# A two-layer decoder on eight cores: expert gates written in place, GpSimd's products held until the routing is done

## What was changed

Gates are written straight to the place where the product will lie (`unweighted(c)`), and GpSimd multiplies them there in place; the ring of gates is gone, and the ring of up copies has six places where it had three. GpSimd makes no product before the routing is done (`comb_done`), and makes its low parts of the keys after products 3, 5, 8, 10, 13 and 15, where they came after 0, 2, 4, 8, 10 and 13. The key projections of TensorE and ScalarE move to chunks 0, 2, 8, 10, 13 and 15, the two folds from chunks 6 and 12 to 4 and 6. VectorE copies the turned routing weights at its chunk 5, not 7; TensorE still turns them at chunk 7. For even heads of the second layer's cross attention ScalarE copies the query ahead by one pair of tiles sooner.

```diff
--- before.py
+++ after.py
@@ -69,9 +69,10 @@
 XE = XD + 2
 XSHIFT = XD
 NQ, NA, NB, NM = 4, 2, 3, 3
-ROUTED, DOWN_LAG = 7, 9
-KEYS_IN_EXPERTS = [0, 2, 4, 8, 10, 13]
-FOLDS_IN_EXPERTS = [6, 12]
+COMBINED, ROUTED, DOWN_LAG = 5, 7, 9
+KEYS_IN_EXPERTS = [0, 2, 8, 10, 13, 15]
+LOWS_IN_EXPERTS = [3, 5, 8, 10, 13, 15]
+FOLDS_IN_EXPERTS = [4, 6]
 SIDE = 2
 
 IN_EXPERTS = sorted([(c, "keys", 8 + k) for k, c in enumerate(KEYS_IN_EXPERTS)] + [(c, "fold", 1 + k) for k, c in enumerate(FOLDS_IN_EXPERTS)])
@@ -278,7 +279,7 @@
         comb_t = sb("comb_t", [P, SEQ], F16)
 
         chunk = split(pr[:].rearrange("p a n -> p (a n)"), SEQ)
-        tnh, uc, ga, h2 = (chunk[:, 3 * k:3 * k + 3, :] for k in range(4))
+        tnh, uc, h2 = chunk[:, 0:3, :], chunk[:, 3:9, :], chunk[:, 9:12, :]
         h_last = qtmp[:, 0, 0:SEQ]
 
         def unweighted(c):
@@ -1361,9 +1362,11 @@
                 for c in range(EC + 1):
                     act.wait_ge(up_out, c + 1)
                     if c >= 3:
-                        act.wait_ge(multiplied, c - 2)
+                        act.wait_ge(gated, c - 2)
+                    if c >= 6:
+                        act.wait_ge(multiplied, c - 5)
                     fn(tnh[:, c % 3, :], bank(UP_BANK[c % 4], P, 0, SEQ), ACT.Tanh, scale=0.5 / UP)
-                    fn(uc[:, c % 3, :], bank(UP_BANK[c % 4], P, SEQ, SEQ), ACT.Copy, scale=0.5 / UP ** 2).then_inc(up_copied, 1)
+                    fn(uc[:, c % 6, :], bank(UP_BANK[c % 4], P, SEQ, SEQ), ACT.Copy, scale=0.5 / UP ** 2).then_inc(up_copied, 1)
                     if c in KEYS_IN_EXPERTS:
                         keys(8 + KEYS_IN_EXPERTS.index(c))
                     elif c in FOLDS_IN_EXPERTS:
@@ -1440,7 +1443,7 @@
                         cross_exps(h, p)
                         if h == 0 and p in (1, 2):
                             query(p + 1, MISC)
-                        elif h and p == (6 if h % 2 else 1) and h + 3 < XH:
+                        elif h and p == (6 if h % 2 else 0) and h + 3 < XH:
                             query(h + 3, MISC)
                         if p == 1 and h > 0:
                             averages_hi(h - 1)
@@ -1563,11 +1566,12 @@
             pool.wait_ge(normed.sem, normed.at(1, QT))
             keys(NPAIR)
 
+            pool.wait_ge(comb_done, 1)
             for c in range(EC + 1):
                 pool.wait_ge(gated, c + 1)
-                g_.tensor_tensor(unweighted(c), ga[:, c % 3, :], uc[:, c % 3, :], ALU.mult).then_inc(multiplied, 1)
-                if c in KEYS_IN_EXPERTS:
-                    keys(8 + KEYS_IN_EXPERTS.index(c))
+                g_.tensor_tensor(unweighted(c), unweighted(c), uc[:, c % 6, :], ALU.mult).then_inc(multiplied, 1)
+                if c in LOWS_IN_EXPERTS:
+                    keys(8 + LOWS_IN_EXPERTS.index(c))
             pool.wait_ge(pack2_in, 32)
             add = lambda to, a, b: g_.tensor_tensor(to, a, b, ALU.add)
             part = lambda n: bias[:, n * D:(n + 1) * D]
@@ -1922,9 +1926,7 @@
             def gate(c):
 
                 dve.wait_ge(up_copied, c + 1)
-                if c >= 3:
-                    dve.wait_ge(multiplied, c - 2)
-                stt(ga[:, c % 3, :], tnh[:, c % 3, :], 1.0, bank(UP_BANK[c % 4], P, 0, SEQ), ALU.add, ALU.mult).then_inc(gated, 1)
+                stt(unweighted(c), tnh[:, c % 3, :], 1.0, bank(UP_BANK[c % 4], P, 0, SEQ), ALU.add, ALU.mult).then_inc(gated, 1)
 
             def weigh(i):
 
@@ -1950,7 +1952,7 @@
                         gate(c)
                     for _ in range(4):
                         next(route, None)
-                    if c == ROUTED:
+                    if c == COMBINED:
                         dve.wait_ge(comb_out, 1)
                         v.tensor_copy(comb_t[0:2 * NE, :], bank(COMB_BANK[0], 2 * NE, 0, SEQ)).then_inc(comb_copied, 1)
                 query_weights()
```

## The program it belongs to

```python
# layer 0, experts (E=32 of width 64, top 8 by groups, plus a shared one)
scores = sigmoid(h @ gate_w.T)          # routing: groups, top 8, weights
combine = one_hot(top8) * weights * 2.5 # [tokens, 32]
g = silu(einsum('th,eih->tei', h, w_gate))
u = einsum('th,eih->tei', h, w_up)
routed = einsum('tei,ehi->th', g * u * combine[:, :, None], w_down)
shared = silu(h @ sh_gate.T) * (h @ sh_up.T) @ sh_down.T
# layer 1, cross attention, 12 heads of 64
q = (x @ Wq.T + bq); k = (ctx @ Wk.T + bk); v = (ctx @ Wv.T + bv)
x = x + softmax(q @ k.T / 8 + mask) @ v @ Wo.T + bo
```

## Baseline

| | |
|---|---|
| time, median of 3 | 257.4 us (256.58 to 260.79) |
| profiled execution, its own time | 256.88 us |
| its span, slowest core | 254.9 us (cores 252.7 to 254.9) |
| busy, share of the span | PE 92%, DVE 71%, ACT 59%, POOL 54% |
| routing, last operation (L1920) | starts at 70.66 us, 0.23 us |
| first and last product on GpSimd (L1568) | start at 62.4 and 86.8 us |
| PE busy in 66-68, 68-70, 70-72 us | 1.07, 1.55, 1.25 of 2.00 us |
| granted clock in 70-72, 72-74, 74-76 us | 0.76, 0.50, 0.88 |
| last weighing (L1938), norm's variance on DVE (L1643), inverse root on GpSimd (L1512) | start at 90.15, 92.84 and 93.20 us |

### Profiler output for the unedited kernel

How to read it: one execution, slowest core, us unless ns; L and a number is a source line. 1 busy time by engine, 2 the same in 40 slices (tenths; PEclk the granted TensorE clock), 3 DMA queues, 4 the chain that set the end, 5 groups by cost and what they waited for, 6 DMA issues and landing times.

```text
span 254.9 us, 5846 instructions; the slowest of 8 cores (252.7 to 254.9 us)
## 1 busy us (share of the span) xinstructions
PE 234.1 (92%) x2264; PEld 171.4 (67%) x2277; DVE 181.3 (71%) x429; ACT 150.3 (59%) x335; POOL 137.2 (54%) x168
## 2 busy tenths in 40 slices
PE   7799898998789999999989999999999999999980
PEld 4436644865568865456546887887887878898640
DVE  2899779966954665989579867766776776776344
ACT  2598765635577634377558656666575585657310
POOL 6054056844585883154297865756657556762111
PEclk9999999999979999999999999999999999999997
DMA  6999800000000003600000422430441342130000
GB/s 137 239 281 365 285 13 0 1 0 3 1 0 3 1 3 80 149 3 3 0 3 10 99 48 63 97 87 23 99 102 34 74 108 61 40 67 0 3 0 21
DMA packets 6377, 16.59 MB, mean 65 GB/s; under 512 B 1126, under 2 KB 2791, under 8 KB 5902
## 3 DMA queue, kind: packets, MB, share of 16 engines
q1 hardware_dynamic: 6350, 16.22, 24.6%
HBM read 8.36 MB, written 0.13 MB: 33 GB/s over the span
## 4 chain that ended last, share of the span: by engine, by line
PE 66%; DVE 14%; ACT 6%; issue 4%; DMA 4%; POOL 3%; SPq 1%; POOLq 0%; DVEq 0%; ACTq 0%
PE ps L1077 9%; PE ps L564 6%; PE ps L1063 6%; PE ps L1062 6%; PE ps L1032 5%; PE ps L1079 4%; DMA ct<-in_ctxT 4%; PE ps L1094 2%; DVE xmax L1982 2%; PE ps L954 2%; POOL pr_l L1480 2%; PE ps L688 1%; PE ps L682 1%; PE ps L642 1%; PE ps L653 1%
## 5 line engine op out<-in xcount | busy, mean ns | idle before, releaser
L1480 POOL TENSOR_TENSOR pr_l<-home 128x512 f16<-128x512 f32 x67 | 64.4, 970 | 37.2 <-ACT home L1412 36.4
L1412 ACT ACTIVATE home<-ps 128x512 f32<-128x512 f32 (+1 forms) x84 | 46.9, 566 | 28.2 <-PE ps L1063 26.5
L1982 DVE TENSOR_REDUCE xmax<-ps 128x1 f32<-128x512 f32 x72 | 47.9, 683 | 9.7 <-PE ps L1032 8.4
L1077 PE MATMUL ps<-c_tok,home 128*128 128x194 f16 (+1 forms) x312 | 49.7, 247 | 0.3 <-DVE pr_l L2043 0.2
L1079 PE MATMUL ps<-c_tok,pr_l 128*128 128x97 f16 (+1 forms) x312 | 46.1, 205 | 0.0
L1062 PE MATMUL ps<-home,wg 128*128 128x256 f16 (+1 forms) x156 | 39.0, 273 | 0.3 <-ACT raw_tok L1406 0.3
L564 PE MATMUL ps<-quiet 128*128 128x512 bf16 x109 | 30.8, 390 | 1.9 <-POOL quiet L1482 1.3
L1077 PEld LDWEIGHTS ps<-c_tok,home 128*128 128x128 bf16 (+1 forms) x312 | 30.3, 97 | 2.3 <-DVE pr_l L2043 0.8
L1079 PEld LDWEIGHTS ps<-c_tok,pr_l 128*128 128x128 f16 (+1 forms) x312 | 30.3, 97 | 1.0
L1063 PE MATMUL ps<-raw_tok,wu 66*128 66x256 f16 (+1 forms) x104 | 26.0, 273 | 0.0
L564 PEld LDWEIGHTS ps<-quiet 128*128 128x128 bf16 x122 | 11.8, 103 | 9.6 <-POOL quiet L1482 1.3
(11 more groups left out here) (333 smaller groups left out, 591.5 us busy)
## 6 DMA issues: line engine op xcount, KB each, us to landing
wg<-keys_h SPq DMA_DIRECT2D x6, 200.1 KB, 2.6
wg<-keys_l SPq DMA_DIRECT2D x6, 200.1 KB, 3.6
wg<-in_wg SPq DMA_DIRECT2D x1, 1088.0 KB, 17.1
wu<-in_wu SPq DMA_DIRECT2D x1, 1088.0 KB, 19.1
wd<-in_wd SPq DMA_DIRECT2D x1, 1088.0 KB, 21.3
wu<-keys_h SPq DMA_DIRECT2D x5, 200.1 KB, 3.7
wg<-ct SPq DMA_DIRECT2D x4, 200.1 KB, 3.0
home<-in_pack SPq DMA_DIRECT2D x1, 768.0 KB, 12.7
```

The costliest lines, as they stand in the source:

```text
L1077: mm(o, xp_high(n, k_, q0, P), c_tok[0:k_, kt, :, :].rearrange("p a c -> p (a c)"), start=(p == 0 and j == 0 and t == 0), stop=False, skip ...
L1412: fn(xp[0:k_, n % 3, 0:w], bank(CROSS_BANK[n % 3], k_, 0, w), ACT.Exp, scale=XD ** -0.5).then_inc(xexp_done, 1)
L1480: sub = lambda to, a, b: g_.tensor_tensor(to, a, b, ALU.subtract)
L1982: red(xmax[:, q // 3, q % 3:q % 3 + 1], bank(b, P, 0, PARTS[q % 3][1]), AX.X, ALU.max).then_inc(xmax_read, 1)
```

## A guess before measuring

GpSimd's products, lows and biases were taken to bound the experts' norm. 257.4 us less 1.1 us (experts) and 0.7 us (cross attention) gave 255.6 us, range 253.4 to 257.9 us.

## Measured

Faster: a run takes 1.1% less time than it did.

The changed kernel takes 253.81 us (253.70 to 253.93, 4 runs), against 257.2 us for the kernel before: a ratio of 0.9885, interval 0.9844 to 0.9927, so about 3 us less (3.4 us by the medians) and under 2%. It lies inside the forecast range, near its lower end; 255.6 us was forecast. The profiled execution took 253.81 us, with spans of 249.9 to 251.7 us (252.7 to 254.9 before).

A forecast was written before the change was run, and what follows sets the result against it.

The forecast's parts named there:

- Without GpSimd beside it the routing is quicker: Experts' routing: holding GpSimd's products saves about 2.9 us over six VectorE steps, of which about 2.5 us comes through.
- GpSimd then bounds the norm, so most of it is lost: Experts' norm: GpSimd's products end near 86.4 us, biases take 5.6 us, inverse root near 92.1 us; 1.1 us gained.
- The half clock behind the routing goes: Behind the routing: the second fold fills TensorE's idle time, and the 0.50 clock (about 2 us lost) should go.
- strongest way to a slower kernel: Experts: key copies stall on late lows, GpSimd's products end 2 us later, 0.50 clock costs another 2 us: about 260 us.
- the query copy: Cross attention: the earlier copy removes VectorE's waits, 1.4 us in four heads, 0.9 us reaching TensorE; 0.7 us counted.

## Afterwards

### Why the prediction was right in its range and low in its gain

**The main cause.** Two things made the gain. In the second layer's cross attention, ScalarE copies the query of a later head one pair of tiles sooner at even heads; alone on the kernel before, this cut the stretch from 120.8 to 119.2 us on all eight cores, 1.6 us. In the experts, the new order of the side jobs (key projections, their low parts, the two folds and the copy of the turned routing weights) is enough: with it alone the inverse root of the norm started 30.2 us after the routing's first step, not 31.8 us, on the seven cores whose clock did not fall. The change as made reached 30.6 us, as holding GpSimd's products until the routing is done took 0.3 us of that back: with the hold taken out it was 30.2 us. 1.2 and 1.6 us make 2.8 us; the ratio of 0.9885 makes 3.0 us of 257.2 us.

**"Without GpSimd beside it the routing is quicker": right.** The prediction counted about 2.9 us in six steps of VectorE, of which 2.5 us would come through. All of it came through, on every core: the routing's last step started 7.56 us after its first, not 10.52 us. With the hold taken out 2.4 us of these 3.0 us came back; the other 0.6 us are the new order's. The six steps, all with two operands in SBUF, went from 0.53-0.92 us to 0.22-0.29 us. The Trainium skill, "SBUF — State Buffer", section "Who interferes with whom", says that a VectorE instruction with two SBUF inputs contends with a GpSimd instruction that reads SBUF, that one blocks the other for the whole instruction, and that a VectorE instruction with at most one SBUF input, outside the two-port modes, does not contend. By that the trace agrees: the gate, which reads one operand from PSUM, took 0.40 to 0.42 us with and without GpSimd beside it.

**"GpSimd then bounds the norm, so most of it is lost": right; that its size came out is in part luck.** The prediction let GpSimd start when the routing ends, work without a pause, and gain 1.1 us at the inverse root. It did run without a pause. On cores whose clock did not fall, the last weighing came 2.6 us sooner and the inverse root only 1.2 us. With the token biases left out of GpSimd's work the inverse root came another 1.4 us sooner, which shows that they held it up. But two errors of about 1.4 us cancelled. The routing ended 0.5 us sooner than forecast (7.8 against 8.3 us after its first step, taken at the end of its last step), and GpSimd needed 17 us from there to the end of its last product where 18 us were counted: in all the inverse root came at 30.6 us, not at 32.0 us. And the sum started from core 2, whose inverse root came at 33.1 us before, 1.3 us after that of cores whose clock had not fallen (31.8 us).

**What the hold is worth: overrated.** The prediction derived the experts' gain from the quicker routing. With the hold taken out, the routing ended 2.4 us later, and the norm came 0.3 us sooner. Held back, GpSimd stands idle for 8.2 us and then has everything before it; not held, it works off four products during the routing and follows TensorE's pace. Both ways its last product starts 24 us after the routing's first step. TensorE and VectorE do gain by the hold (last weighing at 26.2 against 27.2 us), and lose it behind GpSimd's biases. An estimate from this: were the biases made elsewhere, the hold would be worth about 1 us. The inverse root then came at 29.1 us, as measured, 3.0 us behind the last weighing; the same 3.0 us behind 27.2 us make 30.2 us. The kernel without both the hold and the biases was not run.

**Where the new order gains.** The order was run as a whole, and its parts are counted from the traces, not run one by one. The routing ended 0.6 us sooner: two low parts of the keys no longer ran beside it, and the steps they had stretched took 0.29 and 0.22 us, not 0.92 and 0.81 us, while one low part now met another step (0.83 us, 0.20 us before). Behind the routing a fold (1.04 us) left TensorE's work and a key projection (0.51 us) entered it. And TensorE had two stops of 0.2 us there that are gone, one before the routing weights are spread, whose copy on VectorE now starts at 10.6 and not at 12.5 us, and one before a key projection. That is 1.5 of the 1.6 us. In the changed kernel the early fold is worth nothing: with it back behind the routing, the last weighing came 1.1 us later and the inverse root 0.1 us sooner, as GpSimd's end set the norm.

**"The half clock behind the routing goes": right, but it came back elsewhere.** None of the eight cores had it at 69 to 76 us, where three had it before; three had it instead between 91 and 97 us, after TensorE had waited 2.6 us for the norm where it had waited 1.2 us (core 5; the kernel before, then the changed one):

```profile
PE ps L601 <- DVE xs L1646: 1.2, 2, 0.9
PE ps L602 <- DVE xs L1650: 2.6, 2, 1.7
```

They lost 1.5 us each. The prediction's strongest way to a slower kernel ended in this stretch. Its other steps did not come: TensorE stopped for less than 0.1 us before a key projection, and GpSimd ended its products 1.4 us sooner, not 2 us later. The stretch keeps the slowest core from showing more than the others: spans of 251.6 us beside 250.0 us. With the second fold late TensorE waits 1.3 us there, and no core of the profiled execution had the stretch; nor had one behind the norm in the profiled execution of any other kernel here. That the longer wait brings the half clock is therefore likely and not shown, as it comes on some cores and not on others with the same waits.

**The term that was mis-sized: the query copy.** 0.7 us were counted, 1.6 us came. The prediction took TensorE's own wait for VectorE's averages, 0.9 us, as the ceiling. The weight loads of the same turn waited 1.7 us, and those behind a later maximum 1.4 us, as VectorE, late with the averages, was late with that as well: four heads at 0.4 us for each of the two. Of these 3.1 us, 1.4 us came back as a longer wait for GpSimd's low parts (2.0 us, 0.6 us before), which is what the cross attention runs into next.

**The sum.** 255.6 us forecast, 253.8 us measured. Of the 1.8 us between them 0.9 us are the query copy, 0.1 us the experts and 0.2 us the base (257.4 against 257.2 us). The rest is within what the interval of the ratio leaves open (1 us either way).

### What to carry to other kernels

Before crediting a quicker chain, ask which engine ends the stage and whether its work starts sooner or only later and denser. Here the hold made the routing 2.4 us quicker and the kernel no faster, since GpSimd's last product started 24 us after the routing's first step with the hold and without it. Read TensorE's waits from its weight loads as well as its products, count every wait behind the late engine, not only the first, and look for the wait that comes next once these are gone. Take the base of a sum from a core whose clock was not disturbed, and compare marks in the trace over all cores: they settled differences of 0.3 us where the times of ten runs left 1 us open either way.

### What the hardware showed that was not expected

A step of VectorE on 128x2 numbers (the variance, `tensor_scalar`) took 1.49 us on all eight cores when it met a GpSimd operation on one partition (the low part of the token biases, 1x768, 1.63 us long), and 0.17 us with that operation gone. The Trainium skill, "SBUF — State Buffer", section "Who interferes with whom", names `tensor_scalar` among the operations that can enter a two-port mode and then contend with GpSimd; the trace agrees, down to a step of two columns. It works in both directions. VectorE's low part of the query weights, with two SBUF inputs, took 0.95 us with the biases left out. In the kernel before, GpSimd's low part of the biases started during that step and took 2.24 us; in the changed kernel it started after it and took 1.63 us. There a copy of GpSimd on one partition met that step instead and took 1.01 us, where it had taken 0.28 us.
